# Biases of the values and gates carried by the first weight row; one weight split and one low part moved between engines

## The edit

Centred features sum to zero, so the first one is minus the sum of the others, and its weights can be taken off all other rows. Row 0 of the weights then holds the bias, and the first input feature is set to 1. The kernel now loads a second weight tile (`uv_first_sb`, 128 x 768, the first row repeated, with 0 in row 0) and subtracts it on GpSimd; `half_neg` has a zero first column, and `first_col` adds the 1 in the high part's activation and in the low part's subtraction. The bias matmul of each value chunk, its padded tiles and their transfers, and the gates' bias column are gone. The values' high part moves from ScalarE to GpSimd, and the whole split of the values' weights now starts after `h_done[0]`. The gates' split moves to after `eo_done` 4. The last low part (sequence 3, second half) moves from GpSimd to VectorE, and its high part goes ahead of `w2_high(3)` on ScalarE.

```diff
             def load_part(cols, done):
-                sp.dma_start(uv_sb[16:P, cols], uv[16:P, cols]).then_inc(done, 16)
-                sp.dma_start(uv_sb[1:16, cols], uv[1:16, cols]).then_inc(done, 16)
-                sp.dma_start(uv_sb[0:1, cols], uv_first[1:2, cols]).then_inc(done, 16)
+                sp.dma_start(uv_sb[:, cols], uv[:, cols]).then_inc(done, 16)
+                sp.dma_start(uv_first_sb[:, cols], uv_first[:, cols]).then_inc(done, 16)
...
-            pool.wait_ge(vb_split, 2)
-            pool.dma_start(vb_pad[LOW_ROW:LOW_ROW + 1], vb_sb[LOW_ROW:LOW_ROW + 1], accum_op=ALU.add
-                           ).then_inc(vb_done, 16)
-            pool.wait_ge(v_hi_done, 1)
-            pool.tensor_tensor(uv_lo[:, CH:2 * CH], uv_sb[:, CH:2 * CH], uv_hi[:, CH:2 * CH].bitcast(F32), ALU.subtract
-                               ).then_inc(v_lo_done, 1)
+            def less_first(cols, done):
+
+                pool.tensor_tensor(uv_sb[:, cols], uv_sb[:, cols], uv_first_sb[:, cols], ALU.subtract).then_inc(done, 1)
+
+            def high_low(cols, hi_sem, lo_sem):
+
+                pool.tensor_copy(uv_hi[:, cols], uv_sb[:, cols]).then_inc(hi_sem, 1)
+                pool.wait_ge(hi_sem, 1)
+                pool.tensor_tensor(uv_lo[:, cols], uv_sb[:, cols], uv_hi[:, cols].bitcast(F32), ALU.subtract
+                                   ).then_inc(lo_sem, 1)
+
+            U_COLS, V_COLS = slice(0, CH), slice(CH, 2 * CH)
+            pool.wait_ge(v_in, 32)
+            pool.wait_ge(h_done[0], 4)
+            less_first(V_COLS, v_less)
+            pool.wait_ge(v_less, 1)
+            high_low(V_COLS, v_hi_done, v_lo_done)
+            pool.wait_ge(x_in[1], 16)
             for rows_of in (slice(0, EVEN_ROWS), slice(EVEN_ROWS, HALF)):
                 pool.dma_start(fwd_hl[rows_of], fwd_parts[rows_of]).then_inc(fwd_hl_in, 16)
...
+            pool.wait_ge(u_in, 32)
+            pool.wait_ge(spread_done, 2)
+            less_first(U_COLS, u_less)
             pool.wait_ge(g_mm, 2)
...
+            pool.wait_ge(u_less, 1)
+            pool.wait_ge(eo_done, 4)
+            high_low(U_COLS, u_hi_done, u_lo_done)
             low_eo(1)
...
             low_w2(1)
-            low_y(3, 1)
...
-                pe.matmul(o, two_ones[:], vb_pad[:], start=True, stop=False)
-                pe.matmul(o, th, uv_hi[:, CH:2 * CH], start=False, stop=False)
+                pe.matmul(o, th, uv_hi[:, CH:2 * CH], start=True, stop=False)
...
-                act.activation(hl1[t][:, 0], xn1[t], ACT.Copy).then_inc(hi_done, 1)
+                if t == 0:
+                    act.wait_ge(first_set, 2)
+                act.activation(hl1[t][:, 0], xn1[t], ACT.Identity, bias=first_col[:]).then_inc(hi_done, 1)
...
-            act.wait_ge(v_in, 48)
-            act.activation(uv_hi[:, CH:2 * CH], uv_sb[:, CH:2 * CH], ACT.Copy).then_inc(v_hi_done, 1)
...
+            y_high(3, 1)
             w2_high(3)
-            y_high(3, 1)
...
-                dve.tensor_tensor(hl1[t][:, 1], xn1[t], hl1[t][:, 0].bitcast(F32), ALU.subtract).then_inc(lo_done, 1)
+                dve.scalar_tensor_tensor(hl1[t][:, 1], xn1[t], first_col[:], hl1[t][:, 0].bitcast(F32),
+                                         ALU.add, ALU.subtract).then_inc(lo_done, 1)
...
+            def last_low():
+
+                b = B - 1
+                dve.wait_ge(yhi_done, 2 * B)
+                dve.wait_ge(ylo_done, 2 * B - 1)
+                dve.tensor_tensor(y_lo[b % 2][:, 2:4], ys[:], y_hi[b % 2][:, 2:4].bitcast(F32), ALU.subtract
                                   ).then_inc(ylo_done, 1)
...
             prep_lo(0)
+            last_low()
```

More of the change, by code:

```diff
@@ L45 @@
 C_END = C_BG + NE
-LOW_ROW = 32
 R_BL, R_BR, R_END = 0, 3 * P + 1, 3 * P + 1 + CH
@@ L103, in build @@
         half_neg = fb("half_neg", [HALF, P])
-        vb_sb = fb("vb_sb", [LOW_ROW + 1, CH])
+        first_col = fb("first_col", [P, 1])
         row_sb = fb("row_sb", [P, R_END])
@@ L107, in build @@
         uv_sb = fb("uv_sb", [P, UV])
+        uv_first_sb = fb("uv_first_sb", [P, UV])
         iota_i = fb("iota_i", [P, GROUPS, NE], I32)
@@ L174, in build @@
         wr_hi, wr_lo = (mb(n, [P, CH], F32R)[:] for n in ("wr_hi", "wr_lo"))
-        two_ones = mb("two_ones", [P, HALF], F32R)
-        vb_pad = mb("vb_pad", [P, CH], F32R)
-        bu_sb = mb("bu_sb", [P, MC])
         pr.append(mb("pr3", [HALF, 2, CH]))
@@ L203, in build @@
         start_in, rows_in, lagw_in, wo_in = sem("start_in"), sem("rows_in"), sem("lagw_in"), sem("wo_in")
-        lagw0_in, lagw1_in, vb_in, bu_in = sem("lagw0_in"), sem("lagw1_in"), sem("vb_in"), sem("bu_in")
+        lagw0_in, lagw1_in = sem("lagw0_in"), sem("lagw1_in")
         v_in, u_in = sem("v_in"), sem("u_in")
-        padded, vb_split, vb_done = sem("padded"), sem("vb_split"), sem("vb_done")
+        first_set, v_less, u_less = sem("first_set"), sem("v_less"), sem("u_less")
         x_in = [sem(f"x_in{t}") for t in range(T)]
@@ L313, in _ @@
             load_part(slice(0, CH), u_in)
-            sp.dma_start(bu_sb[:], uv[0:1, 0:CH].rearrange("o (c p) -> p (o c)", p=P),
-                         allow_slow_non_contiguous=True).then_inc(bu_in, 16)
             sp.dma_start(row_sb[0:1, R_BR:R_END], rows[:, 3 * P:3 * P + CH]).then_inc(br_in, 16)
@@ L363, in _ @@
             pool.memset(eps_rows[:], 1.0).then_inc(net_eps, 1)
-            pool.memset(two_ones[:].bitcast(F32), 0.0).then_inc(padded, 1)
-            pool.memset(vb_pad[:].bitcast(F32), 0.0).then_inc(padded, 1)
-            pool.wait_ge(consts, 4)
+            pool.memset(half_neg[:], -0.5).then_inc(consts, 1)
+            pool.memset(first_col[:], 0.0).then_inc(first_set, 1)
+            pool.wait_ge(consts, 5)
             pool.affine_select(out=centre[:], in_=centre[:], compare_op=ALU.not_equal, fill=1.0 - 1.0 / D,
                                base=0, pattern=[[-1, P]], channel_multiplier=1).then_inc(picked, 1)
-            pool.wait_ge(picked, 1)
-            pool.wait_ge(padded, 2)
+            pool.affine_select(out=ident[:], in_=ident[:], compare_op=ALU.not_equal, fill=1.0,
+                               base=0, pattern=[[-1, P]], channel_multiplier=1).then_inc(picked, 1)
+            pool.memset(half_neg[:, 0:1], 0.0).then_inc(consts, 1)
+            pool.wait_ge(picked, 2)
+            pool.wait_ge(consts, 6)
+            pool.wait_ge(first_set, 1)
             pool.wait_ge(net_eps, 2)
@@ L379, in _ @@
             pool.memset(net_rows[ONE_ROW:ONE_ROW + 1], 1.0).then_inc(zeroed, 1)
-            pool.memset(two_ones[0:1].bitcast(F32), 1.0).then_inc(padded, 1)
-            pool.memset(two_ones[LOW_ROW:LOW_ROW + 1].bitcast(F32), 1.0).then_inc(padded, 1)
+            pool.memset(first_col[0:1], 1.0).then_inc(first_set, 1)
             pool.wait_ge(zeroed, 3)
-            pool.wait_ge(padded, 4)
+            pool.wait_ge(first_set, 2)
             pool.wait_ge(rows_in, 16)
@@ L388, in _ @@
                                    ).then_inc(rows_scaled, 1)
-            pool.affine_select(out=ident[:], in_=ident[:], compare_op=ALU.not_equal, fill=1.0,
-                               base=0, pattern=[[-1, P]], channel_multiplier=1).then_inc(picked, 1)
             pool.memset(ones[:], 1.0).then_inc(consts, 1)
-            pool.memset(half_neg[:], -0.5).then_inc(consts, 1)
             pool.iota(iota_i[:], pattern=[[0, GROUPS], [1, NE]], base=0, channel_multiplier=0).then_inc(iota_done, 1)
-            pool.wait_ge(vb_split, 2)
-            pool.dma_start(vb_pad[LOW_ROW:LOW_ROW + 1], vb_sb[LOW_ROW:LOW_ROW + 1], accum_op=ALU.add
-                           ).then_inc(vb_done, 16)
-            pool.wait_ge(v_hi_done, 1)
-            pool.tensor_tensor(uv_lo[:, CH:2 * CH], uv_sb[:, CH:2 * CH], uv_hi[:, CH:2 * CH].bitcast(F32), ALU.subtract
-                               ).then_inc(v_lo_done, 1)
+            def less_first(cols, done):
[12 more added lines that the diff above has]
+            pool.wait_ge(x_in[1], 16)
             for rows_of in (slice(0, EVEN_ROWS), slice(EVEN_ROWS, HALF)):
@@ L407, in _ @@
             pool.tensor_tensor(wr_lo, lagw_sb[:, M_R:M_R + CH], wr_hi.bitcast(F32), ALU.subtract).then_inc(wr_lo_done, 1)
[L408 to L413, removed]
             pool.wait_ge(start_in, 16)
@@ L608, in v_chunk @@
                 if k == 0:
-                    pe.wait_ge(padded, 4)
-                    pe.wait_ge(vb_done, 16)
                     pe.wait_ge(v_hi_done, 1)
@@ L881, in _ @@
         def _(act):
-            two = bass.AP(uv.tensor, uv.offset + CH, [[0, 2], [1, CH]])
-            act.dma_start(vb_sb[0:LOW_ROW + 1:LOW_ROW], two).then_inc(vb_in, 16)
             act.preload_act_table_set("sigmoid_and_others")
@@ L1017, in u_silu @@
                 act.wait_ge(u_mm, k + 1)
[L1018 to L1022, removed]
+                act.activation(u[k // MC][:, k % MC], bank[UV_BANKS[k % 4]][:, 0:TOK], ACT.Silu).then_inc(u_act, 1)
             def y_high(b, k):
@@ L1316, in first_low @@
```

(3 more changed lines are left out.)

## The program it belongs to

```python
h = tok(x, W, b)                      # (32, 248, 128): a 128-tap filter per feature
# attention-like block
x = layernorm(h)
u = silu(x @ Wu.T + bu)               # gates, 384 wide
v = silu(x @ Wv.T + bv)               # values, 384 wide
a = rpe_net(idx, Wp, bp, Wl, bl, Wr, br)
y = rfft(v, m) * rfft(a, m)
out = irfft(y, m)[:, :, :n]           # then (u * out) @ Wo.T + bo
h = h + attention
# mixture of 8 experts, the best 2 of each token, 512 hidden features
h = h + ffn(layernorm(h), Wg, bg, W1, b1, W2, b2)
```

## The kernel as it stood

| what | value |
|---|---|
| median of 3 timed runs | 168.96 us (165.78 to 168.99) |
| profiled execution | 165.26 us, span 163.5 us on its slowest core (cores 162.8 to 163.5) |
| TensorE (PE) busy | 156.6 us, 96% |
| VectorE (DVE) busy | 125.3 us, 77% |
| ScalarE (ACT) busy | 128.6 us, 79% |
| GpSimd (POOL) busy | 72.2 us, 44% |
| chain that ended last | PE 81%, DVE 9%, issue 2%, ACT 2%, POOL 2%, DMA 1% |

### Its profile

The page is one execution under the profiler, slowest core; times in us unless marked ns, Lnnn a source line. Parts: engine busy times, 40 slices in busy tenths (PEclk is TensorE's granted clock), DMA queues, the critical chain, the costliest instruction groups (busy, mean ns, idle before and its releaser), DMA issues.

```text
span 163.5 us, 2563 instructions; the slowest of 8 cores (162.8 to 163.5 us)
## 1 busy us (share of the span) xinstructions
PE 156.6 (96%) x798; PEld 129.7 (79%) x798; DVE 125.3 (77%) x255; ACT 128.6 (79%) x235; POOL 72.2 (44%) x82
## 2 busy tenths in 40 slices
PE   7899999999999999899999999999999999999990
PEld 7546798989996888688868788788888888888890
DVE  6996788997999994945973847988985767587673
ACT  3975789999997457868847798696888888999950
POOL 7961614518294953300765548323213431344241
PEclk9999999999999999999999999999999999999997
DMA  3896899980166688716600000000008900000001
GB/s 58 217 238 137 225 262 262 267 169 15 17 113 105 193 181 165 128 55 267 181 4 0 2 0 0 0 0 4 0 16 232 286 30 4 4 0 0 0 0 62
DMA packets 5667, 15.93 MB, mean 97 GB/s; under 512 B 1179, under 2 KB 2338, under 8 KB 5398
## 3 DMA queue, kind: packets, MB, share of 16 engines
q1 hardware_dynamic: 4434, 11.15, 23.4%
q0 software_dynamic: 1216, 4.62, 15.7%
q10 hardware_dynamic: 4, 0.00, 0.0%
HBM read 15.23 MB, written 0.54 MB: 96 GB/s over the span
## 4 chain that ended last, share of the span: by engine, by line
PE 81%; DVE 9%; issue 2%; ACT 2%; POOL 2%; DMA 1%; DVEq 0%
PE ps L826 9%; PE ps L825 9%; PE ps L803 8%; PE ps L807 8%; PE ps L804 8%; PE ps L847 8%; PE ps L685 3%; PE ps L499 3%; PE ps L500 3%; PE ps L501 3%; PE ps L671 3%; PE ps L672 2%; PE ps L673 2%; DVE ys L1300 2%; DVE sc L1178 1%
## 5 line engine op out<-in xcount | busy, mean ns | idle before, releaser
L1474 DVE TENSOR_TENSOR hid_lo<-hid,hid_hi 128x496 fp32r<-128x496 f32 x64 | 48.4, 758 | 23.9 <-ACT hid_hi L1101 23.5
L1095 ACT ACTIVATE hid<-ps,start_sb 128x496 f32<-128x496 f32 x64 | 43.2, 674 | 14.8 <-PE ps L807 12.8
L487 POOL TENSOR_TENSOR h<-h,scaled 128x496 f32<-128x496 f32 x15 | 25.4, 1695 | 58.3 <-DVE scaled L1440 58.3
L1101 ACT ACTIVATE hid_hi<-hid 128x496 fp32r<-128x496 f32 x64 | 39.1, 611 | 0.5
L803 PE MATMUL ps<-hl,w_hi 128*128 128x496 f32 x64 | 26.2, 410 | 0.0
L825 PE MATMUL ps<-hid_hi,w_hi 128*128 128x496 f32 (+1 forms) x68 | 25.5, 375 | 0.0
L826 PE MATMUL ps<-hid_hi,w_lo 128*128 128x496 f32 (+1 forms) x68 | 25.4, 374 | 0.0
L807 PE MATMUL ps<-hl,w_hi 128*128 128x496 f32 x64 | 25.0, 390 | 0.0
L804 PE MATMUL ps<-hl,w_lo 128*128 128x496 f32 x64 | 24.7, 387 | 0.0
L847 PE MATMUL ps<-hid_lo,w_hi 128*128 128x496 f32 x60 | 23.2, 386 | 0.0
L671 PE MATMUL ps<-inv_hl,y_hi 124*128 124x248 f32 x48 | 14.5, 302 | 0.6 <-POOL y_lo L453 0.6
(11 more groups left out here) (209 smaller groups left out, 316.7 us busy)
## 6 DMA issues: line engine op xcount, KB each, us to landing
cb<-comb_dram SPq DMA_DIRECT2D x8, 496.0 KB, 7.4
w_lo<-w POOLq DMA_DIRECT2D x6, 512.0 KB, 5.6
w_raw<-w SPq DMA_DIRECT2D x4, 512.0 KB, 7.3
w_raw<-w SPq DMA_DIRECT2D x2, 1024.0 KB, 5.3
inv_hl<-inv_parts POOLq DMA_DIRECT2D x1, 868.0 KB, 6.5
xt<-x_t SPq DMA_DIRECT2D x2, 375.0 KB, 5.4
lag_table<-lag_dft SPq DMA_DIRECT2D x1, 434.0 KB
fwd_hl<-fwd_parts POOLq DMA_DIRECT2D x1, 434.0 KB, 4.2
```

The lines of the kernel that those rows point to most:

```text
L487: pool.tensor_tensor(h2[t][:], h2[t][:], scaled[e % 2][:], ALU.add).then_inc(added, 1)
L1095: act.activation(hid[j % NH][:], bank[k % 2][:, 0:TOK], ACT.Relu, bias=col(C_B1 + k)).then_inc(hid_r, 1)
L1101: act.activation(hid_hi[j % NR][:], hid[j % NH][:], ACT.Copy).then_inc(hid_h, 1)
L1474: dve.tensor_tensor(hid_lo[k % NR][:], hid[j % NH][:], hid_hi[k % NR][:].bitcast(F32), ALU.subtract).then_inc(hid_l, 1)
```

## Forecast, written ahead of the run

TensorE, busy 156.6 of 163.5 us, bounds the kernel, after an early chain through convolution, centring and norm. Gains of 0.9 + 0.4 + 0.6 = 1.9 us give about 163.7 us; predicted 163.8 us, between 162.4 and 166.9 us.

## On the chip

Run time went down by 0.81%.

| | before | changed |
|---|---|---|
| timed runs, median (lowest) | 166.69 us of 10 (165.78) | 164.78 us of 10 (164.51) |
| profiled execution | 165.26 us, span 163.5 us | 164.82 us, span 163.0 us |
| PE / DVE / ACT / POOL busy | 156.6 / 125.3 / 128.6 / 72.2 us | 156.0 / 128.5 / 126.5 / 70.9 us |

The ratio is 0.9919, with a 95% interval of 0.9893 to 0.9944: faster by 0.8%, or about 1.3 us, where 1.9 us was forecast. A few timed executions were disturbed (up to 184.8 us); the ratios leave them out but the medians of this table do not, so the 1.9 us between the medians is too much.

What follows compares the result with a forecast made beforehand.

Steps and rivals of the forecast that it cites:

- The last low part: Near 67 us: VectorE makes GpSimd's 2.13 us part in about 1 us, removing TensorE's 0.64 us wait; 0.6 us gained.
- The head: Chain into the centring matmul: splitting weights after `ht` saves up to 0.77 us; less possible delays, 0.4 us counted.
- The bias matmuls: Value chunks on TensorE: removing eight matmuls of 0.17 us frees 1.4 us; ScalarE's earlier work limits the gain to 0.9 us.
- free of waits from the first value chunk on: TensorE shows no wait between the first value chunk at about 19 us and 66 us.
- The rival, more traffic: 0.38 MB more load, forward tables about 4 us later, delay ScalarE's first weight copy: near 168.5 us; slower by over 2%: 0.06.

## Afterwards

### Why the prediction was half right

**The main cause.** The change is 0.8% faster (ratio 0.9919, 0.9893 to 0.9944) because of two moves of GpSimd's work; its work on the biases nets to about nothing. With those two moves alone put into the kernel before (the last low part on VectorE, with its high part ahead of the last weight copy, and the low part of the values' weights held until the filter output is written) and all eight bias matmuls kept, the kernel took 164.46 us, and the whole change took 164.48 us on the same chip (before: 165.46 us). Summed from the first convolution step to the end, as means over the eight cores, the traces give 155.30 us for the two moves, 155.09 and 155.29 us for two traces of the changed kernel, and 156.31 us before. The totals agree, the stretches do not all: up to the centring the changed kernel is faster (3.34 and 3.45 us against 3.85 with the two moves), and from there to the values it is slower (8.42 and 8.45 us against 8.07).

**The last low part: right, and larger than said.** The prediction counted 0.6 us, the wait of 0.64 us that TensorE had for GpSimd. Measured alone it is 0.80 us: the stretch from the first up matmul to the last inverse part fell from 3.95 to 3.15 us. The difference is in the reading of the row. The 0.64 us run from the end of the matmul ahead, but matmuls start before their neighbour ends:

```profile
65.57 0.39 PE L804 MATMUL ps<-hl,w_lo 128*128 128x496 f32 x1
65.80 0.39 PE L807 MATMUL ps<-hl,w_hi 128*128 128x496 f32 x1
66.83 0.38 PE L671 MATMUL ps<-inv_hl,y_hi 124*128 124x248 f32 x1 [0.64 <-POOL y_lo L453]
```

From start to start the step took 1.03 us instead of 0.23, so 0.80 us was to be had. VectorE makes the part in 0.96 us (predicted: about 1 us) where GpSimd took 2.13. Behind it the up and down steps are bound by TensorE and handed the gain on: that stretch went from 96.53 to 96.59 us. Timed by itself the move gave a ratio of 0.9987 (0.9952 to 1.0023), so its size rests on the traces.

**The head: right in size.** The prediction counted 0.4 us: up to 0.77 us from the filter's output `ht`, of which VectorE wrote one half in 1.04 us beside GpSimd's subtraction and its twin in 0.27, less what the longer split holds up. In the two traces of the changed kernel the way from the first convolution step to the centring fell by 0.79 and 0.68 us, and 0.32 and 0.35 us were given back: 0.19 and 0.22 us up to the norm's reciprocal, a stretch in which the second convolution runs beside GpSimd, and 0.13 us in the norm, whose high part takes ScalarE 0.69 us instead of 0.60 and whose low part takes VectorE 0.73 us instead of 0.68. That leaves 0.47 and 0.33 us. The picture was coarser than the truth, though, and that the mean came to 0.79 us beside the 0.77 is partly luck. In the profiled execution of before, the slow `ht` is on four of eight cores, those whose input lands latest, 6.88 to 7.20 us. On the others the centring started no sooner than 3.96 us after the first step, with `ht` at 0.28 us: TensorE was in the layers of the small net until then, which ScalarE feeds, and ScalarE had copied bias rows and weights in between (three copies of 0.52 us). The delayed split lifts the first limit. That the removal of the copies lifts the second is read off the order of the rows and was not tried alone, and it does not always do so: on one core of the second trace of the changed kernel, whose input landed at 6.69 us, the centring still came 4.30 us behind it. The slowest core counts, and the four cores with the slow `ht` are the ones with the longest spans (163.4 and 163.5 us, the others 162.8 to 163.1), so in that execution it will have been the split that mattered. It has no run of its own: with both moves the traces sum to 155.30 us, with the last low part alone to 155.56 us, and the timed ratios (0.9930 and 0.9987, on two chips) set them further apart than these 0.26 us. How the gain divides between the two moves is known from the traces alone.

**The bias matmuls: this step failed.** The prediction gave the removal of the eight bias matmuls 0.9 us of their 1.4 us, and put the subtraction that replaces them in the gates' weights at nothing. Taken out alone the matmuls give 0.71 us in the traces (ratio 0.9955, 0.9923 to 0.9987), which is near. But in the changed kernel the stretches from the first value chunk to the first up step sum to 43.59 us, against 43.60 us before: nothing is left. The gates' first row is subtracted by GpSimd between 23.8 and 24.8 us, across VectorE's even and odd sums of the values. These took 1.59 us instead of 1.03, the low part of the lags' transform (`g_lo`) followed late, and TensorE waited 0.80 us ahead of the spectrum on every core. With that one subtraction placed earlier, the stretch from the values to the spectrum fell from 6.57 to 6.01 us: 0.56 us of the loss.

The prediction also read TensorE as free of waits from the first value chunk on. Its matmuls show none, but the weight load of the first spectrum matmul (PEld) already waited for `g_lo` in the kernel before, and waits longer in the changed one:

```profile
PEld ps L499 <- DVE g_lo L1406: 0.6, 1, 0.6
...
PEld ps L503 <- DVE g_lo L1404: 1.6, 1, 1.6
```

So no time was to spare on the chain to `g_lo`, and what is taken off TensorE ahead of it mostly becomes wait (this load waited 1.0 us with the bias matmuls alone taken out).

The other 0.15 us lies ahead of the gates (6.44 us with the bias matmuls alone removed, 6.59 us in the changed kernel). The traces place it in the second group's norm, whose two parts now add the 1: ScalarE's high part takes 0.71 us instead of 0.62 and VectorE's low part 0.73 instead of 0.68, and behind them ScalarE starts `eo_hi` 4.27 us after the first spectrum matmul instead of 4.13, and the second four values 6.06 us after it instead of 5.91. Neither was put back alone.

**The sum.** Forecast were 0.9 + 0.4 + 0.6 = 1.9 us and 163.8 us. The traces give 0.0 + 0.4 + 0.8, or 1.0 to 1.2 us over all stretches, and the timed ratio 1.3 us, at a median of 164.78 us. The direction and the range held; the forecast gain was half as large again as the measured one.

**The rival, more traffic.** The prediction's way to a slower kernel was that ScalarE's first copy of expert weights waits 4 us for loads that are issued later, which it put near 168.5 us (its own sum of 163.7 us and 4 us make 167.7; the rest would be the bias matmuls' gain lost in that wait). The forward tables were issued 3.1 us later (13.86 us against 10.73), but the copy did not wait: it started at 29.33 us, right behind ScalarE's instruction ahead of it, and at 28.53 us before. With 192 KB more loaded into the kernel before, the ratio was 0.9993 (0.9968 to 1.0019). The first convolution step, which waits for the input, started at 6.85 to 7.19 us on the mean in five executions that had the old loads, one of them with those 192 KB added; in three with the change's loads it started at 7.04, 7.16 and 7.52 us. The means of the two groups are 0.27 us apart, less than the executions of either kind differ; whether the change delays the input stays open.

### What to carry to other kernels

Work that a change adds on an idle engine is not free by being off the chain: look up, for the exact stretch in which it will run, what its neighbour does with the same memory, and price both (here one subtraction of 1.02 us on GpSimd cost 0.56 us). A bottleneck engine that loses instructions gains only up to the next chain beside it; here, with the bias matmuls alone taken out, the first four gave 0.17 us of 0.70 and the last four 0.66. When timed ratios are within a third of a per cent of each other, compare stretches between fixed marks on every core, since they repeat within a few hundredths of a microsecond where whole times do not.

### What the runs showed of the hardware

VectorE and GpSimd hold each other up, and whether they do depends on where the operands lie. `ee`, the first step of the convolution, with two inputs in SBUF (the working memory; TensorE writes to another, PSUM), took 1.22 us instead of 0.48 when it started 0.04 us behind a GpSimd subtraction of 1.00 us, a scan 0.72 instead of 0.42 beside a GpSimd copy of 0.56 us, and `ht`, a product with one column, 1.04 instead of 0.28. The Trainium skill's page "SBUF — State Buffer", section "Who interferes with whom", says that a VectorE instruction with two SBUF inputs contends with a GpSimd instruction that reads SBUF, that one in a two-port mode contends with GpSimd as well, and that whichever starts first holds the shared ports for its whole instruction. The rows of `ee` and the scan agree; for `ht`, with one tile as input, it would have to be the two-port mode, which no view shows. Products that read PSUM went on untouched, as this timeline of the changed kernel shows:

```profile
32.04 1.81 DVE L1280 TENSOR_TENSOR pr<-ps,spec 124x768 f32<-124x768 f32 x2
32.09 1.86 POOL L445 TENSOR_TENSOR eo_lo<-eo,eo_hi 124x768 fp32r<-124x768 f32 x1
```

All sixteen products of this kind took 0.94 to 0.96 us each, whatever GpSimd did. Whoever comes second pays: at 58.76 us of the changed kernel GpSimd's `y_lo`, started 0.2 us behind VectorE's `spread`, took 2.16 us instead of the 1.84 us at 52.4 us, and VectorE's `ys`, started 0.4 us behind `y_lo`, took 2.58 us instead of 0.95. That collision is in the kernel before too (`ys` 2.59 us), and the change leaves it.

Not expected either: the changed kernel's first input landed 0.5 us later in one execution than in another (the first step at 7.52 and at 7.04 us on the mean), as much as most of the effects studied here.
